# Weighting a gathered unit in one VectorE instruction or in two of half the blocks

## The edit

The blocks that VectorE multiplies are cut in the middle, and one instruction is issued for each half. Both add one to the semaphore `prod`, so the reduction waits for twice the count.

```diff
-        v = gat[:].rearrange("p (k c) -> p k c", c=CG)[:, blocks:, :]
-        wv = bd.wts[:].rearrange("p n (k a) -> p (n k) a", a=1)[:, n * KP * 4 + blocks:(n + 1) * KP * 4, :]\
-            .to_broadcast([P, KP * 4 - blocks, CG])
-        nc.vector.tensor_tensor(v, v, wv, ALU.mult).then_inc(self.prod, 1)
+        middle = (KP * 4 + blocks) // 2
+        for lo, hi in ((blocks, middle), (middle, KP * 4)):
+            v = gat[:].rearrange("p (k c) -> p k c", c=CG)[:, lo:hi, :]
+            wv = bd.wts[:].rearrange("p n (k a) -> p (n k) a", a=1)[:, n * KP * 4 + lo:n * KP * 4 + hi, :]\
+                .to_broadcast([P, hi - lo, CG])
+            nc.vector.tensor_tensor(v, v, wv, ALU.mult).then_inc(self.prod, 1)
         if g == 0 and m >= 2:
             dve.wait_ge(self.stored[m % 2], 16 * (m // 2))
-        dve.wait_ge(self.prod, n + 1)
+        dve.wait_ge(self.prod, 2 * (n + 1))
```

## The program it belongs to

```python
# per image, group and output pixel; Cg = 32, K*K = 9 points
samp = (v00 * (1 - wx) + v01 * wx) * (1 - wy) + (v10 * (1 - wx) + v11 * wx) * wy
return jnp.einsum('hwpc,hwp->hwc', samp, m)
```

## The kernel as it stood

| | |
|---|---|
| median of 3 runs | 13847.79 us |
| profiled execution | 13856.55 us |
| its span in the trace | 13854.9 us |
| VectorE (DVE) busy | 9752.7 us, 70%, 9864 instructions |
| TensorE (PE) busy | 8459.1 us, 61% |
| ScalarE (ACT) busy | 4858.1 us, 35% |
| GpSimd (POOL) busy | 9276.9 us, 67% |
| multiplications of gathered units (L164) | 1024, 1094.8 us busy |
| reductions of gathered units (L170) | 1024, 2162.2 us busy |

### Its profile

How to read it: one execution, slowest core, us unless ns; L and a number is a source line. 1 busy time by engine, 2 the same in 40 slices (tenths; PEclk the granted TensorE clock), 3 DMA queues, 4 the chain that set the end, 5 groups by cost and what they waited for, 6 DMA issues and landing times. The chain is left out here.

```text
span 13854.9 us, 109997 instructions
## 1 busy us (share of the span) xinstructions
PE 8459.1 (61%) x32544; PEld 4121.3 (30%) x32544; DVE 9752.7 (70%) x9864; ACT 4858.1 (35%) x13537; POOL 9276.9 (67%) x9221
## 2 busy tenths in 40 slices
PE   5783657356665558456665568456665567466667
PEld 3241324132332324232332324232232324222223
DVE  6745986569775987669775987669775887644443
ACT  3232543145331543145331553145321553122221
POOL 0005777777777777777777777777777777777771
PEclk7896778667887679767887679767887679788888
DMA  1002121421133111421233111421233111432221
GB/s 72 9 22 66 54 62 53 117 81 53 60 86 110 53 52 60 115 82 53 60 86 110 52 52 59 111 84 54 60 86 110 52 53 60 109 129 81 96 83 49
DMA packets 905628, 1001.99 MB, mean 72 GB/s; under 512 B 697681, under 2 KB 707921, under 8 KB 893074
## 3 DMA queue, kind: packets, MB, share of 16 engines
q0 software_dynamic: 294912, 604.57, 15.3%
q1 hardware_dynamic: 610066, 389.88, 9.2%
HBM read 814.38 MB, written 179.39 MB: 72 GB/s over the span
## 5 line engine op out<-in xcount | busy, mean ns | idle before, releaser
L133 POOL DMA_INDIRECT gat<-corner_tables,idx x9216 | 9276.4, 1007 | 4277.2 <-issue 2772.3
L170 DVE TENSOR_REDUCE dcn<-gat 128x32 f32<-128x1152 f32 x1024 | 2162.2, 2111 | 287.8 <-ACT gat L150 254.3
L150 ACT ACTIVATE gat<-gat,wts 128x32 f32<-128x32 f32 x8752 | 1905.4, 306 | 639.0 <-DMA gat<-corner_tables,idx 638.3
L797 PE MATMUL PS<-hc,ident 128*128 128x512 f32 (+2 forms) x4096 | 1965.3, 640 | 242.4 <-DVE hc L841 199.8
L164 DVE TENSOR_TENSOR gat<-gat,wts 128x1152 f32<-128x1152 f32 (+3 forms) x1024 | 1094.8, 1069 | 942.0 <-DMA gat<-corner_tables,idx 827.8
L864 DVE TENSOR_TENSOR_SCAN hs<-dA,PS 128x1024 f32<-128x1024 f32 x672 | 1531.3, 2279 | 45.5 <-ACT dA L814 18.1
L797 PEld LDWEIGHTS PS<-hc,ident 128*128 128x128 f32 x4096 | 1017.2, 281 | 866.1 <-issue 475.5
L1152 ACT ACTIVATE E<-PS,nmax 128x1024 f32<-128x1024 f32 x512 | 570.5, 1114 | 876.1 <-DVE nmax L1209 737.1
L1073 PE MATMUL PS<-ident,E 128*128 128x128 f32 x4096 | 591.6, 291 | 357.3 <-ACT ET L1142 203.6
L841 DVE TENSOR_TENSOR hc<-hs,PS 128x1024 f32<-128x1024 f32 x672 | 801.6, 1193 | 0.8 <-PE PS L776 0.8
L1742 PE MATMUL PS<-late_M,wp 128*32 128x512 f32 x4480 | 612.8, 696 | 255.9 <-DVE wp L1783 173.2
(11 more groups left out here) (251 smaller groups left out, 10996.0 us busy)
## 6 DMA issues: line engine op xcount, KB each, us to landing
gat<-corner_tables,idx POOLq DMA_INDIRECT x9216
corner_tables<-xp SPq DMA_DIRECT2D x1024, 64.0 KB, 2.2
D<-in_dist_dram SPq DMA_DIRECT2D x8, 4096.0 KB, 14.4
keep_scratch<-X SPq DMA_DIRECT2D x15, 2048.0 KB, 12.7
weighted<-M SPq DMA_DIRECT2D x56, 512.0 KB, 2.7
late_M<-weighted SPq DMA_DIRECT2D x7, 4096.0 KB, 14.2
wqkv<-in_qkv_w_dram SPq DMA_DIRECT2D x8, 3072.0 KB, 11.7
X<-keep_scratch SPq DMA_DIRECT2D x12, 2048.0 KB, 21.2
```

What stands on the lines that cost most here:

```text
L133: nc.gpsimd.indirect_dma_start(bd.gat[n % self.NG][:, k * 4 * CG:(k + 1) * 4 * CG], None, bd.rows, bass.IndirectOffsetOnAxis(ap=bd.idx[:, ...
L150: ins = nc.scalar.activation(block, block, ACT.Copy, scale=weights[:, i:i + 1])
L170: nc.vector.tensor_reduce(bd.dcn[m % 2][:, g * CG:(g + 1) * CG], gat[:].rearrange("p (k c) -> p c k", c=CG), AX.X, ALU.add).then_inc(self. ...
L797: mm = nc.tensor.matmul(PS[:, p.ybank(d, h), 0:p.hl], self.ident[:], src[:, j, h * p.hl:(h + 1) * p.hl], start=(c == 0 and j == 0), stop=( ...
```

## Measured

The kernel needs nearly the same time, 0.24% less.

Over 11 runs of each, the kernel went from 13845.18 us (median, 13834.36 to 13850.56) to 13814.28 us (13804.38 to 13817.13): a ratio of 0.9976, 95% interval 0.9967 to 0.9985. It is 31 us faster.

What follows compares the result with a forecast made beforehand. VectorE was taken to set the pace in the scans, with DMA waits or TensorE covering much elsewhere. 23 us in the scans plus 17 us from the other units made 40 us (0.29%): 13888 us, range 13864 to 13925.

Steps and rivals of the forecast that it cites:

- What an extra instruction costs VectorE: Each of 1024 units on VectorE: 158 ns fixed cost less 84 ns overlap, about 74 ns; at most 76 us.
- The scans: 316 units of 512 elements, no idle time before them: 0.074 us each, 23 us, all on the path.
- The other 708 units: Units outside the scans, 52 us: about a third, 17 us, on the path; the rest wait for DMA or beside busier TensorE.
- nothing is removed: All units: the change takes no work away and adds one VectorE instruction to each, 1024 in all.
- The waits for DMA in front of the multiply: Idle time ahead of the 1152-element form (544.9 us) and 832-element form (263.0 us), where units wait for DMA anyway.
- The way to the other side: Outside the scans VectorE keeps step with gathers and ScalarE; only part of 23 us shows: 13865 us; within 0.2%, chance 0.27.

## Afterwards

### Why the prediction of a slower kernel was wrong

The kernel became 31 us faster (13845.18 to 13814.28 us), where 13888 us was forecast. The main cause is on GpSimd, which gathers each unit by nine indirect DMAs before VectorE multiplies it by its weights. A gather that GpSimd begins while VectorE multiplies two SBUF operands is held, and ends only some 0.82 us behind the end of that instruction, where it else takes 0.95 us in all. With two halves it is released, in 281 of 298 cases, behind the half in which it began: what gathers take beyond their undisturbed length on account of this multiply fell from 307 to 177 us, and in stages that wait for gathers the time fell with it. With the multiply exchanged for an instruction of the same length with one SBUF input, the holding was gone and the kernel took 13727.3 us, 115 us less.

**What an extra instruction costs VectorE: right.** Every one of the 1024 units gets one more instruction. The forecast was 74 ns a unit, worked out from the multiply's forms and the overlap of independent instructions. Measured from the multiply's start to the reduction's, it was 68 to 69 ns.

**The scans: right.** They were forecast to lose 23 us for 316 units, all on the path. They were 24 us longer in the trace, and with the halves in the scans alone the kernel was 21 us slower. With one instruction there and halves elsewhere it took 13784.17 us, 30 us less than the change as given.

**The other 708 units: wrong, in size and sign.** A third of their 52 us, 17 us, was put on the path. With the halves only there, the kernel was 59 us faster. The step that failed is "nothing is removed": only VectorE's own time was counted, and the time that its instructions add to GpSimd's gathers (307 us before, 177 us after) stood in the sum at nothing. The waits for DMA in front of the multiply (544.9 us for the largest form) were read as cover in which the cost would vanish. They were also where a gain could show, if something made the gathers come earlier. With the change they shrank to 457.7 us.

**What the profile of before already showed.** The gathers' mean was 1007 ns with a median of 947, and all 9216 are the same instruction, so some were held by something. In the timeline a gather of 2.10 us starts 0.06 us into a multiply, and one that starts during the reduction takes 0.95 us. The pattern holds throughout: of the gathers that start at least 0.06 us into a VectorE instruction and 0.2 us before its end, with no other VectorE instruction still running, all 680 that start in an elementwise instruction on two SBUF tensors (TENSOR_TENSOR) are longer than 0.98 us, but none of the 913 in one with an input in PSUM, nor of the 1196 in a reduction from SBUF. The Trainium skill, in "SBUF — State Buffer", section "Who interferes with whom", says that a VectorE instruction with two SBUF inputs contends with a GpSimd instruction that reads SBUF, since its second input comes through a shared read interface, and that the reduction doesn't contend. This trace agrees: multiplies of two SBUF operands hold gathers that read their indices from SBUF, and the reductions, one-input ones in the multiply's place among them, hold none. The same list adds, marked as inferred, that such a two-input instruction does not stall a DMA that GpSimd issues; for these gathers the measurement says that it does.

**The way to the other side: the wrong one.** The prediction's alternative was that the cost stays hidden (13865 us); a gain had a chance of 3%. No mechanism was looked for by which VectorE's instructions act on another engine without a semaphore.

**Cut in two, or only shortened?** With the last block cut off, the same number of instructions but one of them nearly as long as before, the kernel was 33 us slower, GpSimd's gathers busy for 9229.5 us. So what counts is how long the instruction is that holds the gathers. In four pieces outside the scans it took 13804.26 us, 20 us more than in two: the shorter hold took 55 us off GpSimd's busy time, but the two further instructions cost each full unit 138 ns on VectorE.

**Where the gain was made.** With the halves in the preparation stage alone, 114 units, the kernel took 13816.28 us, 26 us less than before. In that stage VectorE's idle time ahead of the multiplies fell from 86 to 39 us with the change. The other clear part is the steps ahead of the scans, where ScalarE waits for the same gathers: 800.3 us before, 787.4 with the change, 776.6 with halves outside the scans only, all over eight images of one traced execution each.

**A part that the holding doesn't explain.** The norm ahead of the gram matrix, with the gram's first matmuls, went from 298.1 to 282.5 us in the traces. An image takes some 38 us there when TensorE is granted 1.2 GHz for 6.8 us early in the gram's matmuls, and 34.3 us when it stays at 2.4 GHz. Of the first seven images this fell on all seven before and on two after. It doesn't go with the holding: with the multiply exchanged for an instruction that holds nothing, the row is 296.5 us with one such instruction a unit and 275.8 us with two. So up to 16 of the 41 us between the two traces are TensorE's clock. How much of the 31 us between the medians, no run here shows, nor what decides whether the clock falls.

### What to carry to other kernels

When an engine beside GpSimd gets other instructions, look at how long GpSimd's own instructions take, by their mean against their median, and lay the long ones over VectorE's timeline; engines act on each other without a semaphore. A wait for a transfer hides a cost only so long as the change leaves the transfer's own start alone. And cut long VectorE instructions on two SBUF operands only in stages where the gathers set the pace: in the stages where VectorE does, each cut is a plain loss (here 59 us gained with halves outside the scans, 21 us lost with halves inside).

### What was not expected of the hardware

- A gather held by a multiply ends 0.82 us behind the multiply's end (816 to 822 ns from the 10th to the 90th of 100 among the 603 before), wherever in it the gather starts. Undisturbed it takes 0.95 us. Whether it is held is decided close to its start: before, none of the 132 gathers that start within 0.1 us ahead of a multiply is held by it, of the 73 that start up to 0.06 us into it 24 are, and all 90 of those that start 0.06 to 0.2 us into it. So what is held seems to be a read at the very beginning of the gather; that is worked out from these times and not measured by itself.
- The second of two multiplies directly behind each other mostly doesn't hold the gather again that waited through the first (281 of 298; one takes 1.50 us from 5703.10, ending at 5704.60, while the pair ran to 5704.45). The other 17 waited through both, and what sets them apart stays open.
- Two SBUF inputs are not the only way to hold a gather. A TENSOR_SCALAR that reads and writes one SBUF tensor of 128 x 1024 (`fd`, L1683) held all 34 gathers that started in it before, at least 0.06 us behind its start and 0.2 us ahead of its end; those that write to PSUM (from `hc` and `hs`) held none of 28.
- A reduction over an axis of length one, with one SBUF input, costs VectorE about the same as the multiply of two (1345 and 1353 ns for 1152 elements), but doesn't hold the gathers.
